# Where the redone steps get their rows, how wide they are spread, split powers in the first 8 tiles, and 11 warm-up rounds instead of 12

## The chip, the cores and the metric

The kernel runs on one core of a Trainium2 chip. The core has five engines with a queue of instructions each: TensorE (PE, with its weight loads as PEld), VectorE (DVE), ScalarE (ACT), GpSimd (POOL) and SyncE (SP), which here issues the DMAs. Each engine works its queue in order and waits on semaphores that others raise. The metric is the device time of one execution in microseconds (us).

## The reference, cut to what matters

```python
x = x + conv_block(ln_c(x)) + transposed conv_block(...)        # both equal per token: no mixing of tokens
t = tokens(x)                                                   # (4, 16384, 128)
Wx = ln(t) @ W.T                                                # "w_x"
Wx = batchnorm(Wx)                                              # mean and variance over all 65536 tokens
yt = sigmoid(Wx[:, t] + yt @ V.T)                               # for t = 0 ... 16383, yt starts at 0
out = t + y
# conv_block per token: t=ln0(x); a=t+Wout@silu(ln1(t)); k=relu(Wkey@whiten(ln2(a)))**2
#                       out=a+sigmoid(Wrecep@..)*(Wvalue@k)
```

There are 4 sequences of 16384 tokens with 128 channels. Everything up to `Wx` is computed per token; the batch normalization needs all tokens; the recurrence is serial in the token.

## The kernel before, in words

**Two stages.** The first, `phase1`, works through NT = 128 tiles of 512 tokens. It is a software pipeline: in step m every engine does its part for tiles m, m-1, ... m-10. Steps 0 to 14 are written out, then comes a loop of 4 steps per turn, then the rest up to step 137, where the pipeline drains. Each tile's x' (the block's output) and w_x (its product with the centred W') are stored to DRAM.

**The powers.** Layer norm needs 1/sqrt(variance). POOL computes it as a power, 8 columns at once: in step m the 4 columns of LN0 of tile m together with the 4 of LN1 of tile m-1 (`rs_a`, L934 and L938), later the 8 of LN2 and of the last norm (`rs_b`, L957 and L965). The first norm's power of tile m therefore waits for the statistics of LN1 of tile m-1 (`aggr1_ok`). The way round is: power (POOL) -> `shift0` (DVE L618) -> `xn` (ACT L838) -> times g0, plus b0 (POOL L949, L952) -> statistics of LN1 (DVE L556, L562) -> the next power. The last two tiles' powers of the last norm are taken alone (4 columns, L962) and spread by diagonals (DVE L699), a product with ones (PE L492) and DVE L706. The factors of every tile are also stored as rows in `rs_rows`.

**Setting up.** At the start DVE scales the row of g0 (L693, waits for the DMA of `ln0_rows`), and PE and DVE prepare products of the weights in two parts: PE L475 to L477, DVE L578 to L582 (`prepare_products`, in step 1), PE L480 to L483, DVE L586 to L592 (`prepare_halves`, in step 2).

**The recurrence stage.** The tokens of a sequence are cut into 256 columns of L = 64 consecutive tokens, and step s computes token s of all 1024 columns at once, in 4 groups of 256 columns. A column needs the last state of the column before it. That one is found by warm-up rounds over the last WARM = 12 tokens of each column (the influence of the start fades), and at the end DVE L776 to L786 compare the states with those that the rounds gave; if any differs by more than 2^-21, the whole recurrence is done token by token. A round or step is, for each group, PE L496 (V times y, two passes), DVE L726 (plus w_x times scale, in PSUM), ACT L885 (sigmoid). POOL L983 adds y to x', SP stores it and loads x' and w_x 18 steps ahead (`SLOTS`). The last 12 steps' w_x lie in `tail`.

**Redone steps.** For 17 steps (`REDO`: 19, 21, ... 51) w_x isn't loaded. It is computed again: `spread` (PE L509) puts the stored row of factors on all partitions, 4 products of 256 columns with a picked row, DVE L741 (`scaled`) multiplies x' by it, and PE L526 multiplies by `wfs_T`, which is W' times the batch-norm scale, ahead of PE L527 (V times y). The rows are fetched after `phase1` (SP L346), and split into two halves of precision by DVE L756 and L760 in steps 1 and 2 of the recurrence. W' is turned by PE in step 2, copied by DVE and scaled over a diagonal in step 3, multiplied by PE in step 6, and copied by DVE in step 8.

## Time and profile before

| | us |
|---|---|
| median of 3 runs | 1541.49 (1541.41 to 1543.02) |
| the profiled execution | 1542.79 |
| its span, first to last instruction | 1541.0 |

| stretch of the span | what runs there |
|---|---|
| 0 to 60 | the pipeline fills |
| 60 to 1268 | 9.95 us for each tile, PE busy all the time |
| 1268 to 1335 | the pipeline drains, batch norm |
| 1335 to 1358 | warm-up rounds |
| 1358 to 1397 | steps 0 to 17 |
| 1397 to 1503 | steps 18 to 51, every other one redone |
| 1503 to 1541 | the last 12 steps, POOL's last sums, the comparison |

PE is busy for 1481.9 us (96% of the span), DVE 88%, ACT 87%, POOL 73%. The span is the time between the first and the last instruction; the time of the execution holds 1.8 us more.

### The profile page before, as it was taken

The page shows a single profiled execution, that of the slowest core. Times are in us where ns is not written, and L with a number is a line of the kernel's source. Part 1 is how long each engine was busy: PE and PEld are TensorE (multiplying, and loading weights), DVE is VectorE, ACT ScalarE, POOL GpSimd, SP SyncE. Part 2 cuts the span into 40 slices and gives each one's busy share as a digit, 9 for nine tenths or more (in the row PEclk, how much of TensorE's full clock was granted, in tenths as well). Part 3 has the DMA queues.
Part 4 walks back from the last instruction along what each step waited for, and adds up shares of the span by engine and source line. Part 5 has one row for each costly group of instructions (what it writes and reads, how often), then busy time and mean ns, then how long its engine had stood idle before and what let it go on. Part 6 is the DMA issues. An engine that isn't in the chain of part 4 may idle for free.

```text
span 1541.0 us, 33330 instructions
## 1 busy us (share of the span) xinstructions
PE 1481.9 (96%) x6592; PEld 1026.0 (67%) x6592; DVE 1360.2 (88%) x5724; ACT 1339.1 (87%) x2742; POOL 1132.6 (73%) x1055
## 2 busy tenths in 40 slices
PE   4999999999999999999999999999999999889995
PEld 2666666666666666666666666666666666467783
DVE  4799999999999999999999999999999986796549
ACT  3899999999999999999999999999999987576555
POOL 5777777777777777777777777777777773269888
PEclk9999999999999999999999999999999999999998
DMA  2345455554555555554555555666665553699997
GB/s 95 126 142 160 159 157 164 164 163 151 156 156 156 161 164 164 158 152 159 154 156 163 164 163 177 206 209 212 212 200 191 183 178 125 236 337 418 418 405 290
DMA packets 126949, 296.73 MB, mean 193 GB/s; under 512 B 21620, under 2 KB 21748, under 8 KB 126904
## 3 DMA queue, kind: packets, MB, share of 16 engines
q1 hardware_dynamic: 126184, 295.39, 58.1%
q10 hardware_dynamic: 720, 0.86, 0.2%
q8 instruction: 14, 0.23, 0.1%
q14 instruction: 31, 0.25, 0.1%
HBM read 194.98 MB, written 101.20 MB: 192 GB/s over the span
## 4 chain that ended last, share of the span: by engine, by line
PE 92%; DVE 2%; ACT 2%; issue 1%; POOL 1%; DMA 0%; SPq 0%; DVEq 0%; POOLq 0%; ACTq 0%
PE bank L415 28%; PE bank L394 11%; PE bank L399 10%; PE bank L401 10%; PE bank L400 10%; PE bank L406 7%; PE bank L465 7%; PE bank L496 6%; PE bank L526 2%; PE bank L527 2%; ACT tail L885 1%; PE bank L509 1%; DVE ln_rows L776 1%; POOL rs_a L938 0%; DMA arena<-rs_rows 0%
## 5 line engine op out<-in xcount | busy, mean ns | idle before, releaser
L415 PE MATMUL bank<-arena,value_T 128*128 128x512 f32 x1024 | 481.4, 592 | 0.4 <-DVE arena L687 0.4
L949 POOL TENSOR_TENSOR arena<-arena,ln_rows 128x512 f32<-128x512 f32 x128 | 165.0, 1289 | 240.4 <-ACT arena L838 240.4
L556 DVE BATCH_NORM_STATS2 st<-arena 128x6 f32<-128x128 f32 x1536 | 317.1, 273 | 8.3 <-POOL arena L952 8.3
L399 PE MATMUL bank<-y_hi,key_lo 128*128 128x512 f32 x512 | 324.0, 633 | 0.0
L415 PEld LDWEIGHTS bank<-arena,value_T 128*128 128x128 f32 x1024 | 183.9, 190 | 133.9 <-issue 122.6
L394 PE MATMUL bank<-ident,arena 128*128 128x128 f32 x1536 | 233.7, 275 | 13.7 <-ACT arena L845 12.0
L838 ACT ACTIVATE arena<-arena,shift,rs_a 128x128 f32<-128x128 f32 x512 | 209.8, 482 | 21.1 <-DVE shift L618 18.9
L394 PEld LDWEIGHTS bank<-ident,arena 128*128 128x128 f32 x1536 | 188.3, 143 | 51.5 <-ACT arena L845 15.5
L938 POOL TENSOR_TENSOR rs_a<-veps_a,neg_half 128x8 f32<-128x8 f32 x129 | 211.4, 1639 | 14.5 <-POOL veps_a L934 6.6
L965 POOL TENSOR_TENSOR rs_b<-veps_b,neg_half 128x8 f32<-128x8 f32 x130 | 214.2, 1647 | 10.3 <-POOL veps_b L957 0.2
L845 ACT ACTIVATE arena<-arena,shift,rs_a 128x128 f32<-128x128 f32 x512 | 210.0, 483 | 4.4 <-DVE shift L632 4.4
L401 PE MATMUL bank<-y_hi,key_hi 128*128 128x512 f32 x512 | 201.9, 394 | 0.0
L400 PE MATMUL bank<-y_lo,key_hi 128*128 128x512 f32 x512 | 201.6, 394 | 0.0
L952 POOL TENSOR_TENSOR arena<-arena,ln_rows 128x512 f32<-128x512 f32 x128 | 165.0, 1289 | 10.1
L945 POOL TENSOR_TENSOR arena<-arena 128x512 f32<-128x512 f32 x128 | 164.1, 1282 | 7.0 <-PE bank L465 4.8
L556 DVE BATCH_NORM_STATS2 ste<-bank 128x6 f32<-128x128 f32 x512 | 114.1, 285 | 42.6 <-PE bank L394 39.3
L406 PEld LDWEIGHTS bank<-small_T,arena 128*128 128x128 f32 x1024 | 136.2, 194 | 15.0 <-ACT arena L866 4.3
L829 ACT ACTIVATE y_hi<-arena 128x512 fp32r<-128x512 f32 x128 | 80.8, 631 | 74.5 <-issue 52.2
L406 PE MATMUL bank<-small_T,arena 128*128 128x128 f32 x1024 | 138.0, 279 | 2.7 <-ACT arena L866 2.6
L400 PEld LDWEIGHTS bank<-y_lo,key_hi 128*128 128x128 f32 x512 | 98.2, 192 | 60.8 <-issue 60.3
L399 PEld LDWEIGHTS bank<-y_hi,key_lo 128*128 128x128 f32 x512 | 97.7, 191 | 60.9 <-issue 60.4
L465 PE MATMUL bank<-arena,wf_T 128*128 128x512 f32 x254 | 130.1, 593 | 1.2 <-DVE arena L611 1.2
(155 smaller groups left out, 3061.9 us busy)
## 6 DMA issues: line engine op xcount, KB each, us to landing
arena<-rs_rows SPq DMA_DIRECT2D x130, 512.0 KB, 4.9
arena<-in_x_t SPq DMA_DIRECT2D x128, 256.0 KB, 4.7
arena<-in_x_c SPq DMA_DIRECT2D x128, 256.0 KB, 5.2
x_prime<-arena SPq DMA_DIRECT2D x128, 256.0 KB, 2.1
w_x<-arena SPq DMA_DIRECT2D x128, 256.0 KB, 4.9
ahead<-x_prime SPq DMA_DIRECT2D x40, 512.0 KB, 6.3
out<-ahead SPq DMA_DIRECT2D x40, 512.0 KB, 7.2
arena<-x_prime SPq DMA_DIRECT2D x24, 512.0 KB, 8.6
```

What stands on the lines that cost most here:

```text
L394: mm = pe.transpose(bank[:, j * C:(j + 1) * C], tile[:, j * C:(j + 1) * C], ident[:, :])
L399: pe.matmul(bank, lo, m_hi, start=True, stop=False)
L400: pe.matmul(bank, hi, m_lo, start=False, stop=False)
L401: return pe.matmul(bank, hi, m_hi, start=False, stop=True)
L406: mm = pe.matmul(bank[:, j * C:(j + 1) * C], tile[:, j * C:(j + 1) * C], weights, start=True, stop=True)
L415: return pe.matmul(p_kv[:, :], value_T[:, j * C:(j + 1) * C], hid[j], start=(j == 0), stop=(j == HB - 1))
L465: pe.matmul(p_wx[:, :], wf_T[:, :], xp[n6 % 2], start=True, stop=True).then_inc(wx_mm, 1)
L556: s_ = dve.bn_stats(st[k][:, 6 * j:6 * j + 6], tile[:, j * C:(j + 1) * C])
L838: s_ = act.activation(xn[:, j * C:(j + 1) * C], x_tok[n0 % 2][:, j * C:(j + 1) * C], ACT.Identity, bias=shift0[:, j:j + 1], scale=rs_a[n0 ...
L845: s_ = act.activation(u[:, j * C:(j + 1) * C], t0[n1 % 2][:, j * C:(j + 1) * C], ACT.Identity, bias=shift1[:, j:j + 1], scale=rs_a[(n1 + P ...
L938: pool.tensor_tensor(rs_a[n0 % 2][:, :], veps_a[:, :], neg_half[:, :], ALU.pow).then_inc(rs_a_ok, 1)
L965: pool.tensor_tensor(rs_b[:, 0:2 * BLK], veps_b[:, :], neg_half[:, :], ALU.pow).then_inc(rs_b_ok, 1)
```

## The change

- LN0's and LN1's powers are taken apart (4 columns each) in steps 0 to 7, LN0's first (`filling`).
- DVE's scaling of g0's row stands behind the first tile's LN0 statistics; POOL waits for it ahead of its first product, PE waits for the second part of the setting up only ahead of step 3's products.
- The rows' buffer is cleared by POOL in step 128 of `phase1`, the rows are fetched by SP in step 132, cast by ACT behind its last tile, and the second halves are subtracted by POOL behind its last power.
- W' is turned by PE at the end of `phase1`, copied by ACT, scaled by POOL as soon as the batch-norm scale is there, turned back by PE in step 2 and copied by DVE in step 4. The diagonal and one product go.
- `spread` is 2 products of 512 columns instead of 4 of 256.
- 11 warm-up rounds instead of 12; `TAIL` keeps the 12 steps' w_x where they were, and `REDO` stays the same.

```diff
-    WARM = 12
+    WARM, TAIL = 11, 12
+    FILL = 8
@@ SP
+            def load_rows():
+                sp.wait_ge(rows_zero, 1)
+                raw = rs_rows.rearrange("(n k c) -> n k c", k=2, c=N)
+                for t in range(TPS):
+                    first = TPS * REDO[0] + t + PAIR_B
+                    rows = raw[first:first + 2 * TPS * (len(REDO) - 1) + 1:2 * TPS, 1, :]
+                    for at in (0, SQ):
+                        sp.dma_start(rse_rows[t][at:at + len(REDO), :], rows).then_inc(rse_raw, 16)
+                if m == NT + 4:
+                    load_rows()
-            sp.wait_ge(rse_split, 1)
-            (the same four DMAs, behind the loop over the steps)
@@ PE
+                if is_tile(base, n3, 0):
+                    pe.wait_ge(dve_prep, 13)
-            pe.wait_ge(dve_prep, 13)
             phase1(pe, step)
...
+            pe.wait_ge(relu_ok[1], NT)
+            pe.transpose(banks[4][:, 0:C], wf_T[:, :], ident[:, :]).then_inc(wf_turned, 1)
@@ spread
-                for g in range(G):
-                    at = g * CH % N
-                    mm = pe.matmul(rse_spread(i, g), row_pick[:, i:i + 1].to_broadcast([RP, C]), rse_parts[g * CH // N][:, at:at + CH],
-                                   start=True, stop=True)
+                for t in range(TPS):
+                    mm = pe.matmul(banks[4 + 2 * (i % 2) + t][:, :], row_pick[:, i:i + 1].to_broadcast([RP, C]),
+                                   rse_parts[t], start=True, stop=True)
@@ PE, steps of the recurrence
                 if s == 2:
-                    pe.transpose(banks[6][:, 0:C], wf_T[:, :], ident[:, :]).then_inc(wf_turned, 1)
-                if s == 6:
-                    pe.wait_ge(diag_ok, 2)
-                    pe.matmul(banks[7][:, 0:C], wf[:, :], diag[:, :], start=True, stop=True).then_inc(wfs_mm, 1)
+                    pe.wait_ge(wf_scaled, 1)
+                    pe.transpose(banks[7][:, 0:C], wf[:, :], ident[:, :]).then_inc(wfs_mm, 1)
@@ DVE
+                    if filling(base, n1):
+                        wait(dve, rs_0_ok, base + n1 + 1)
+                    else:
+                        wait(dve, rs_a_ok, base + n1 + 1)
...
+                if is_tile(base, n0, 0):
+                    prepare_rows()              # waits for rows_ready, scales g0_row
-                if s == 1:
-                    dve.wait_ge(rse_raw, 16 * 2 * TPS)
-                    (2 casts of the rows)
-                if s == 2:
-                    (2 subtractions)
-                if s == 3:
-                    dve.wait_ge(wf_turned, 1)
-                    dve.tensor_copy(wf[:, :], banks[6][:, 0:C]).then_inc(diag_ok, 1)
-                    dve.tensor_scalar(diag[:, :], ident[:, :], bn_scale[:, 0:1], None, ALU.mult).then_inc(diag_ok, 1)
-                if s == 8:
+                if s == 4:
                     dve.wait_ge(wfs_mm, 1)
                     dve.tensor_copy(wfs_T[:, :], banks[7][:, 0:C]).then_inc(wfs_ok, 1)
@@ ACT, behind phase1
+            act.wait_ge(rse_raw, 16 * 2 * TPS)
+            act.wait_ge(hid_mm[3], NT)
+            for t in range(TPS):
+                act.activation(rse_parts[t], rse_rows[t], ACT.Copy).then_inc(rse_cut, 1)
             (the last two tiles' w_x, the sigmoid's table)
+            act.wait_ge(wf_turned, 1)
+            act.wait_ge(kv_mm, NT)
+            act.activation(wf[:, :], banks[4][:, 0:C], ACT.Copy).then_inc(wf_ok, 1)
@@ POOL, step
+                if filling(base, n0):
+                    wait(pool, aggr_ok["0"], base + n0 + 1)
+                    (veps_a, then the power of LN0, 4 columns) -> var_0, rs_0_ok
+                    wait(pool, aggr_ok["1"], base + n0 - PAIR_A + 1)
+                    (veps_a, then the power of LN1, 4 columns) -> var_a, rs_a_ok
...
+                if is_tile(base, n0, NT):
+                    pool.memset(ln0_rows[:, :], 0.0).then_inc(rows_zero, 1)
@@ POOL, behind phase1
-            pool.memset(ln0_rows[:, :], 0.0).then_inc(rse_split, 1)
+            pool.wait_ge(rs_b_ok, NT + PAIR_B)
+            for t in range(TPS):
+                pool.wait_ge(rse_cut, t + 1)
+                wait(pool, rse_split, t)
+                pool.tensor_tensor(rse_parts[t][SQ:RP, :], rse_rows[t][SQ:RP, :], rse_parts[t][SQ:RP, :].bitcast(f32),
+                                   ALU.subtract).then_inc(rse_split, 1)
             (the power of the batch norm)
+            pool.wait_ge(bn_ready, 1)
+            pool.wait_ge(wf_ok, 1)
+            pool.tensor_tensor(wf[:, :], wf[:, :], bn_scale[:, 0:1].to_broadcast([C, C]), ALU.mult).then_inc(wf_scaled, 1)
```

POOL's queue at steps 0 and 1 of the pipeline, before (up to step 1's product); `rs_a` holds the powers of both norms, L949 and L952 are the product and the sum with the rows of LN0:

```order
L934 TENSOR_TENSOR veps_a<-mv_a,eps_a 128x8 [waits aggr0_ok,dve_prep,pool_prep]
L938 TENSOR_TENSOR rs_a<-veps_a,neg_half 128x8 [waits var_a]
L949 TENSOR_TENSOR arena<-arena,ln_rows 128x512 [waits xn_ok]
L952 TENSOR_TENSOR arena<-arena,ln_rows 128x512 [waits xg_ok]
L934 TENSOR_TENSOR veps_a<-mv_a,eps_a 128x8 [waits rs_a_ok,aggr1_ok,aggr0_ok]
L938 TENSOR_TENSOR rs_a<-veps_a,neg_half 128x8 [waits var_a]
L949 TENSOR_TENSOR arena<-arena,ln_rows 128x512 [waits t0_ok,xn_ok]
```

The same place of POOL's queue after the change:

```order
L949 TENSOR_TENSOR veps_a<-mv_a,eps_a 128x4 [waits aggr0_ok]
L953 TENSOR_TENSOR rs_a<-veps_a,neg_half 128x4 [waits var_0]
L955 TENSOR_TENSOR veps_a<-mv_a,eps_a 128x4
L957 TENSOR_TENSOR rs_a<-veps_a,neg_half 128x4 [waits var_a]
L979 TENSOR_TENSOR arena<-arena,ln_rows 128x512 [waits xn_ok,dve_prep]
L982 TENSOR_TENSOR arena<-arena,ln_rows 128x512 [waits xg_ok]
L949 TENSOR_TENSOR veps_a<-mv_a,eps_a 128x4 [waits rs_a_ok,aggr0_ok]
L953 TENSOR_TENSOR rs_a<-veps_a,neg_half 128x4 [waits var_0]
L955 TENSOR_TENSOR veps_a<-mv_a,eps_a 128x4 [waits aggr1_ok]
L957 TENSOR_TENSOR rs_a<-veps_a,neg_half 128x4 [waits var_a]
```

LN0's power no longer waits for `aggr1_ok`; LN1's does, and stands between it and the product.

POOL's queue at the end of `phase1`, before; `rs_b` are the last two tiles' powers, `bn_small` is the batch norm's:

```order
L962 TENSOR_TENSOR rs_b<-veps_b,neg_half 128x4 [waits turned,var_b]
L945 TENSOR_TENSOR arena<-arena 128x512 [waits wx_mm,xp_stored1,xp_tr,xt_ok,rkv_ok]
L957 TENSOR_TENSOR veps_b<-mv_b,eps_b 128x8 [waits rs_b_ok,aggre_ok,aggr2_ok]
L962 TENSOR_TENSOR rs_b<-veps_b,neg_half 128x4 [waits turned,var_b]
L971 MEMSET ln_rows 128x1024
L973 TENSOR_TENSOR bn_small<-bn_small,neg_half 128x1 [waits bn_dve]
```

and after (`value_T` is where `wf`, the turned W', lies):

```order
L987 TENSOR_TENSOR veps_b<-mv_b,eps_b 128x8 [waits rs_b_ok,aggre_ok,aggr2_ok]
L992 TENSOR_TENSOR rs_b<-veps_b,neg_half 128x4 [waits turned,var_b]
L1007 TENSOR_TENSOR y_hi<-ln_rows,y_hi 17x512 [waits rse_cut,rs_b_ok]
L1007 TENSOR_TENSOR y_lo<-ln_rows,y_lo 17x512 [waits rse_split,rse_cut]
L1011 TENSOR_TENSOR bn_small<-bn_small,neg_half 128x1 [waits bn_dve,rse_split]
L1014 TENSOR_TENSOR value_T<-value_T,bn_scale 128x128 [waits wf_ok,bn_ready]
```

In place of one clearing there are two subtractions behind the last power, and the scaling of W' behind the batch norm's.

DVE's queue from the last warm-up rounds to step 18, before (4 rows of L726 are one round or step; `y_hi` and `y_lo` hold the rows of the redone steps here):

```order
L726 SCALAR_TENSOR_TENSOR bank<-tail,bn_scale,bank 128x256 x44
L726 SCALAR_TENSOR_TENSOR bank<-ahead,bn_scale,bank 128x256 x8
L756 CAST y_hi<-ln_rows 49x512
L756 CAST y_lo<-ln_rows 49x512
L726 SCALAR_TENSOR_TENSOR bank<-ahead,bn_scale,bank 128x256 x4
L760 TENSOR_TENSOR y_hi<-ln_rows,y_hi 17x512
L760 TENSOR_TENSOR y_lo<-ln_rows,y_lo 17x512
L726 SCALAR_TENSOR_TENSOR bank<-ahead,bn_scale,bank 128x256 x4
L764 COPY value_T<-bank 128x128
L765 TENSOR_SCALAR value_T<-ident,bn_scale 128x128
L726 SCALAR_TENSOR_TENSOR bank<-ahead,bn_scale,bank 128x256 x20
L768 COPY value_T<-bank 128x128
```

and after:

```order
L746 SCALAR_TENSOR_TENSOR bank<-tail,bn_scale,bank 128x256 x40
L746 SCALAR_TENSOR_TENSOR bank<-ahead,bn_scale,bank 128x256 x20
L777 COPY value_T<-bank 128x128
L746 SCALAR_TENSOR_TENSOR bank<-ahead,bn_scale,bank 128x256 x20
L746 SCALAR_TENSOR_TENSOR bank<-arena,bn_scale,bank 128x256 x32
```

Four instructions of the first steps became one copy behind step 4, and there are 4 rows fewer of `tail` for the round that is gone.

## Rows read from the trace of the kernel before

**Rows 1.** The page: the chain that ended last, by engine.
```profile
PE 92%; DVE 2%; ACT 2%; issue 1%; POOL 1%; DMA 0%; SPq 0%; DVEq 0%; POOLq 0%; ACTq 0%
```

**Rows 2.** Busy time by stretch: PE, PEld, DVE, ACT, POOL; clock, DMA share, GB/s.
```profile
60.00:1268.00 1208.00, 1207.95 (x5464) 826.80 (x5462) 1138.31 (x5084) 1136.46 (x2308) 912.93 (x849) 1.00 0.54 169
...
1360.00:1380.00 20.00, 15.13 (x61) 11.69 (x61) 18.76 (x35) 12.11 (x29) 17.19 (x14) 0.91 0.81 284
...
1411.00:1500.00 89.00, 89.00 (x405) 71.33 (x406) 44.24 (x116) 52.38 (x117) 76.71 (x63) 1.00 1.02 413
```

**Rows 3.** Timeline (start, length, engine, line): setting up, 10 to 21 us.
```profile
10.05 0.63 PE L477 MATMUL bank<-small_T,arena 128*128 128x128 f32 x2
...
11.33 0.66 DVE L578 COPY arena<-bank 128x512 f32<-128x512 f32 x1
...
20.00 0.86 DVE L556 BATCH_NORM_STATS2 st<-arena 128x6 f32<-128x128 f32 x4
```

**Rows 4.** Timeline of steps 2 to 4 of the filling pipeline, 24 to 45 us.
```profile
24.41 1.65 POOL L938 TENSOR_TENSOR rs_a<-veps_a,neg_half 128x8 f32<-128x8 f32 x1
...
28.01 1.26 POOL L949 TENSOR_TENSOR arena<-arena,ln_rows 128x512 f32<-128x512 f32 x1 [1.96 <-ACT arena L838]
...
30.86 1.65 POOL L965 TENSOR_TENSOR rs_b<-veps_b,neg_half 128x8 f32<-128x8 f32 x1
...
32.76 1.64 POOL L938 TENSOR_TENSOR rs_a<-veps_a,neg_half 128x8 f32<-128x8 f32 x1
...
41.16 1.64 POOL L938 TENSOR_TENSOR rs_a<-veps_a,neg_half 128x8 f32<-128x8 f32 x1
...
44.38 0.76 PE L399 MATMUL bank<-y_hi,rec_lo 128*128 128x512 f32 x1 [1.52 <-DVE y_lo L628]
```

**Rows 5.** Timeline: a power of 4 columns in the drain.
```profile
1321.10 1.02 POOL L962 TENSOR_TENSOR rs_b<-veps_b,neg_half 128x4 f32<-128x4 f32 x1
```

**Rows 6.** Timeline: the last powers' diagonals, 1328 to 1331 us.
```profile
1328.45 0.95 POOL L971 MEMSET ln_rows<- 128x1024 f32 x1
...
1328.54 0.95 DVE L699 TENSOR_SCALAR arena<-ident,rs_b 128x128 f32<-128x128 f32 x1
...
1330.08 0.69 DVE L706 TENSOR_TENSOR arena<-arena,bank 128x512 f32<-128x512 f32 x1
```

**Rows 7.** Timeline: steps 0 to 10 of the recurrence.
```profile
1358.53 1.70 ACT L885 ACTIVATE ahead<-bank,bn_bias 128x256 f32<-128x256 f32 x4 [0.15 <-DVE bank L726]
1360.38 1.70 ACT L885 ACTIVATE ahead<-bank,bn_bias 128x256 f32<-128x256 f32 x4 [0.15 <-DVE bank L726]
...
1366.95 1.74 DVE L760 TENSOR_TENSOR y_lo<-ln_rows,y_lo 17x512 fp32r<-17x512 f32 x1
...
1383.89 1.27 ACT L885 ACTIVATE arena<-bank,bn_bias 128x256 f32<-128x256 f32 x3 [0.15 <-DVE bank L726]
```

**Rows 8.** Timeline of PE: a redone step, and 512-column products of the same number type.
```profile
64.12 0.47 PE L399 MATMUL bank<-y_hi,rec_lo 128*128 128x512 f32 x1
64.42 0.39 PE L400 MATMUL bank<-y_lo,rec_hi 128*128 128x512 f32 x1
...
1413.44 0.70 PE L526 MATMUL bank<-ahead,value_T 128*128 128x256 f32 x2
...
1417.09 0.50 PE L509 MATMUL bank<-y_hi,row_pick 49*128 49x256 f32 x2
...
1417.75 0.48 PE L496 MATMUL bank<-ahead,small_T 128*128 128x256 f32 x1
```

**Rows 9.** Timeline: POOL's sums in the redone steps and at the end, and DVE there.
```profile
1438.61 5.14 POOL L983 TENSOR_TENSOR arena<-arena 128x512 f32<-128x512 f32 x4 [1.03 <-ACT arena L885]
...
1509.62 24.56 POOL L983 TENSOR_TENSOR ahead<-ahead,tail 128x512 f32<-128x512 f32 x20
...
1525.21 9.25 DVE L776 TENSOR_TENSOR ln_rows<-tail,zero_warm 128x256 f32<-128x256 f32 x1 [0.64 <-ACT tail L885]
```

**Rows 10.** Timeline of SP: its last load of x'.
```profile
1504.70 0.33 SPq L315 DMA_DIRECT2D ahead<-x_prime  x1
```

64 lines of the change are left out of this document (35 added, 29 removed).

## The prediction

> **What bounds the kernel now.** I read the page's chain first: it lies on PE for 92% of the span [rows 1]. An average like this says nothing of single stretches, so the busy times by stretch come next [rows 2]. From 60 to 1268 us PE is busy for 1207.95 of 1208 us at full clock, and the change touches nothing there: these 1208 us stay. Three stretches are left. Up to 60 us the timeline shows a chain that goes round through POOL, DVE and ACT [rows 3, 4]. Around 1328 us the last two tiles' powers wait on DVE [rows 6]. In the recurrence PE is busy for only 15.13 of the 20 us from 1360 to 1380, with the clock at 0.91, and for all of 1411 to 1500 [rows 2]; there DMA's share is 1.02, so the DMA engines are as full as PE, and the chain's verdict has to be held against that.
>
> **The filling pipeline.** A step takes 8.35 us (24.41 to 32.76) and then 8.40 us [rows 4]: the power of 8 columns 1.65, 1.95 until `xn` is there and the product starts at 28.01, the product and the sum together 2.6, the other norms' power 1.65 from 30.86, and some 0.5 us of small sums. A power of 4 columns takes 1.02 us [rows 5]. After the change LN0's is alone in this round, 0.63 us shorter; LN1's (0.3 + 1.02) fits into the 1.95 in which POOL waits for `xn`. That is 0.63 us for each of steps 3 and 4.
>
> Steps 0 to 2 gain more, since there is no other norm's power yet and LN0's power no longer stands behind LN1's statistics: it runs beside them. What is late next is DVE, with the setting up. The copy L578 started at 11.33 but its product ended at 10.68 (10.05 + 0.63) [rows 3]; with DVE ahead of time it starts about 0.6 us sooner, and all behind it too, up to the statistics of tile 2, which go from 20.00 to 19.4. Those take 0.86 us, with their means 1.4 (estimate: four means at half the price), LN1's statistics of tile 1 behind them again 1.4: tile 2's `shift0` can go at 22.2. Before, it went when the power of 24.41 ended, at 26.06 [rows 4]. That is 3.9 us, and with steps 3 and 4 it is 3.9 + 2 x 0.63 = 5.2 us. DVE's earlier start (the scaling of g0's row goes behind the first statistics) and PE's later wait lie under this. The first f32r product of PE, which waited for the power of 41.16, comes at 39.2 instead of 44.38. From there on PE and ACT set the pace, steps 5 to 7 add nothing, and everything up to 1268 us is 5.2 us earlier. Bounds: 3.2 if LN1's way still holds every step (5 x 0.63), 6.2 if steps 5 to 7 gain half of theirs too.
>
> **The drain.** The clearing (0.95 us [rows 6]) goes to step 128, where POOL has nothing to do. SP's four DMAs of 34 KB go ahead of step 133, where SP waits for DVE anyway; ACT's two casts (about 0.6 us each) go into 8 us in which it waits. I cost these at nothing: SP's and ACT's gaps cover them, and if the rows landed more than 8 us late, ACT would hold up the last two tiles' w_x by what is over.
>
> The subtractions are another thing. POOL starts them when its last power ends, at 1328.5, and at that moment DVE starts the second four diagonals (L699). Before, the first of those four took 0.95 us instead of about 0.27, and ended as POOL's clearing did, 1328.45 to 1329.40 [rows 6]; L776 took 9.25 us beside POOL's sums [rows 9]; L760 took 1.74 us beside one of them [rows 7]. So such a DVE instruction waits while POOL's runs. A subtraction of 512 columns costs POOL about 1.28 us (5.14 / 4 [rows 9]); if the two alternate with the four diagonals, both are waited for: 2 x 1.28 less the 0.68 that the clearing cost, 1.9, and I take 2.0 with the hand-overs. L706 (1330.08) stands behind the diagonals on DVE and all of the batch norm behind it, so the end moves by the same. Bounds: 0 (DVE's four go through first) to 2.5.
>
> The Trainium skill says the same of the place ("SBUF — State Buffer", section Who interferes with whom): VectorE and GpSimd share a pair of ports, whoever issues first has it for the whole instruction, and the other is blocked fully. By that rule DVE, if it issues first, waits for at most the two subtractions, 1.9 us again; without the rule the sum would have 0 here. The 0.95 us agree with it.
>
> **Warm-up.** One round less. Rounds and steps follow each other at 1.85 us (1358.53 to 1360.38 [rows 7]): 1.9 us, bounds 1.8 to 2.2. PE's slow start in the first rounds stays.
>
> **The first steps of the recurrence.** From step 0 (1358.53) to step 10 (1383.89) it takes 25.36 us [rows 7]; ten steps at 1.85 are 18.5. So DVE's four instructions, the wait for them and the low clock behind it cost 6.8 us. They go; one copy of 128x128 on DVE and one product on PE stay (about 0.3 us each, mostly hidden). 6.6 us, bounds 6.0 to 6.9. POOL's scaling of W' (POOL waits for the first state for more than 20 us there) costs nothing.
>
> **The spread.** From its first product to the next step's it is 1417.75 - 1417.09 = 0.66 us for 4 x 256 columns [rows 8]. Two products of 512 columns: the first 0.30 to the next start (64.12 to 64.42), the second 0.25 like the others of this kind, 0.56 together. 0.10 us, 17 times: 1.7 us. The columns are the same 1024; what goes is the price of two starts. Bounds: 0.02 each (only the columns count) to 0.2, so 0.4 to 3.4.
>
> **Sum.** -5.2 + 2.0 - 1.9 - 6.6 - 1.7 = -13.4 us. The profiled execution took 1542.79 us, so it would take 1529.4; the median of the runs lies 1.3 us lower, 1541.49, so 1528.1 us.
>
> **Does the gain reach the end?** POOL's sums do: they run behind each other at 24.56 / 20 = 1.23 us [rows 9], 2.46 us for a step, while a step without redoing takes 1.85. In steps 0 to 18 POOL falls behind by 19 x 0.61 = 11.6 us. It catches up in the redone steps: a pair of steps takes 6.17 us, in which POOL idled 1.03 with sums of 1.28; at 1.23 it gains 6.07 - 4.92 = 1.15 us a pair, so it needs 10 of the 17 pairs. The last 12 steps are POOL's again, before and after. So what is saved ahead of step 51 counts in full.
>
> **Rivals.**
> 1. *The DMA engines hold the redone steps.* For: their share is 1.02 at 413 GB/s from 1411 to 1500 [rows 2]; while w_x is still loaded, a pair moves 5 x 0.52 MB, 6.3 us, and PE's pair will take 6.07. Against: SP's last load goes out at 1504.70 [rows 10] and POOL reads it in its last pair of sums, 1534 [rows 9]; 20 us of slack are more than the 10 saved here. If they held, the recurrence would keep its length: -5.2 + 2.0 - 1.9 = -5.1, 1536.4 us.
> 2. *The filling gains only the shorter power*, 3.2 us, because the setting up or ACT is later than I read: 1530.1 us. With DVE's steps falling further behind it is like 1531.
> 3. *DVE's diagonals go through ahead of the subtractions:* the 2.0 us don't come, 1526.1 us.
> 4. *Slower: 11 rounds don't suffice.* The comparison at the end then finds a difference above 2^-21 = 4.8e-7, and 16384 tokens are done one by one, each PE, DVE and ACT in turn, about 1 us (estimate, a round's three instructions at small width): some 16000 us more. It decides as soon as one of 131072 values is over. Against: a round shrinks a difference by the sigmoid's slope, at most 1/4 and about 1/5 here; 1/5 to the tenth power of a start of 0.1 is 1e-8, and 0.1 / 4^10 = 1e-7 still lies below.
> 5. *The change doesn't do what it says:* the casts still wait in step 1 because the rows come late; then 6.6 shrinks. The order rules this out, DVE has none of them there.
>
> **How the numbers follow.** My forecast (everything within its bounds) 60%; rival 2 12%; rival 3 13%; rival 1 9%; rival 4 1%; 5% for something that is neither, most of it small (a stall such as code loading that comes or goes elsewhere). The bounds together: best -6.2 + 0 - 2.2 - 6.9 - 3.4 = -18.7, worst -3.2 + 2.5 - 1.8 - 6.0 - 0.4 = -8.9; not all turn out the same way, so the range is 1523.5 to 1534.0 us. About 0.2% (3 us) is what a measurement can tell from no change. Faster 0.96, within 0.02, slower 0.02.
>
> **What would show it.** After: POOL's LN0 power at about 36.6 instead of 41.16, and the first f32r product of PE at 39.2 instead of 44.38. A second and third L699-like diagonal of over 1 us beside POOL's L1007. Sigmoids of steps 0 to 10 at 1.85 us each without a gap. Spread to next step 0.56 instead of 0.66 us. POOL idle in the last pairs of redone steps; if it never idles there, its sums bound the stage and part of the gain is lost. Waits of DVE L761 or POOL L1022 for DMA would speak for rival 1. A span over 1534 us without these, or the tokens one by one, would make the prediction wrong.

## The result

The changed kernel takes 1532.41 us in the median of 4 runs (1532.00 to 1533.36), against 1541.49 us: 9.1 us less. The ratio on record is 0.9933, with a 95% interval of 0.9917 to 0.9949; the two medians by themselves give 0.9941, inside it. The kernel is faster by more than its interval, and by less than 1%. The forecast was 13.4 us less. The time lies 4.3 us above the 1528.1 us of the sum, inside the range. The profiled execution took 1532.42 us, its span 1530.6 us, 10.4 us less than the profiled span before. (The execution profiled before happened to be 1.3 us above its median, this one is at its median: 1.3 of the 4.3 us are that, 3.0 us are missing in the sum.)

The page of the changed kernel: GB/s in 40 slices of the span, and the chain by engine.

```profile
GB/s 105 120 165 166 158 154 153 155 164 165 159 151 160 155 158 165 165 155 153 158 154 164 165 156 175 208 211 211 220 206 173 179 177 145 180 366 409 416 409 346
...
PE 93%; DVE 2%; ACT 2%; DMA 1%; issue 1%; POOL 1%; ACTq 0%; SPq 0%; DVEq 0%; POOLq 0%
```

Against [rows 1] DMA's share of the chain has gone from 0% to 1%. The 409 to 416 GB/s of the last full slices, from about 1378 to 1492 us, are not new: the page before has 405 to 418 there. What the chain holds of DMA at the drain are the small stores of the turned rows and the load behind them (start, length):

```profile
1312.41 3.76 DMA rs_rows<-rs_turn
1316.19 4.60 DMA arena<-rs_rows
```

In the kernel before, only the load is in it, with 4.59 us. At the start the chain now also holds the weights' transfer, 5.65 us up to PE's first product.

The two spans are cut at four instructions that both kernels have: DVE's aggregation of the BatchNorm parts of the first 122 tiles (3.4 us long, near 1306), PE's first warm-up product, PE's first product of step 0, and POOL's last block of 20 sums. The stretches between them add up to the 10.4 us. Each figure is of one execution:

| stretch | before | after | difference | forecast |
|---|---|---|---|---|
| start to the aggregation | 1312.45 | 1306.96 | -5.5 | -5.2 |
| to the first warm-up product (the drain) | 22.91 | 26.31 | +3.4 | +2.0 |
| warm-up rounds | 23.70 | 22.30 | -1.4 | -1.9 |
| step 0 to POOL's last block | 150.56 | 143.69 | -6.9 | -6.6 - 1.7 |
| POOL's last block to the end | 31.38 | 31.34 | 0.0 | 0 |

The filling pipeline in the changed kernel (timeline: start, length, engine, line), the rows that answer to [rows 3] and [rows 4]:

```profile
8.43 0.80 PE L490 MATMUL bank<-small_T,center 128*128 128x128 f32 x2 [8.43 <-DMA value_T<-in_value]
...
11.47 0.69 DVE L595 COPY arena<-bank 128x512 f32<-128x512 f32 x1 [2.28 <-PE bank L492]
...
20.06 0.86 DVE L569 BATCH_NORM_STATS2 st<-arena 128x6 f32<-128x128 f32 x4
...
22.90 0.16 DVE L638 SCALAR_TENSOR_TENSOR shift<-mv_a,rs_a 128x4 f32<-128x4 f32 x1
...
29.55 1.01 POOL L953 TENSOR_TENSOR rs_a<-veps_a,neg_half 128x4 f32<-128x4 f32 x1
...
37.26 1.01 POOL L953 TENSOR_TENSOR rs_a<-veps_a,neg_half 128x4 f32<-128x4 f32 x1
...
39.84 0.76 PE L412 MATMUL bank<-y_hi,rec_lo 128*128 128x512 f32 x1 [0.82 <-DVE y_lo L648]
```

A step of the fill now takes 7.71 us (29.55 to 37.26) instead of 8.35 to 8.40, as worked out. LayerNorm 0's power stands at 37.26, not 36.6, and the first f32r product at 39.84, not 39.2: the whole of it is 0.6 us late, because the copy L595 started at 11.47, 0.14 us later than before and not 0.6 us sooner. DVE was there ahead of time, as forecast, and waited 2.28 us for PE, which waited for the weights' last transfer until 8.43 (7.76 before, in both cases the wait of PE's first product). Counted from that product, the copy comes after 3.04 us instead of 3.57. So some 0.5 us of the forecast gain are there, and a later transfer hid them. Over the twelve executions in the document with the powers apart, PE's first product starts between 7.91 and 8.51 and its first f32r product between 38.16 and 39.84; the one shown here is the latest. Why the transfer is later than 7.76 in all of them is open.

The drain, timeline of DVE and POOL in the changed kernel:

```profile
1320.87 0.69 DVE L628 TENSOR_TENSOR arena<-bank,arena 128x512 f32<-128x512 f32 x1 [4.71 <-DMA arena<-rs_rows]
...
1324.01 3.96 DVE L719 TENSOR_SCALAR arena<-ident,rs_b 128x128 f32<-128x128 f32 x8
...
1325.02 1.26 POOL L1007 TENSOR_TENSOR y_hi<-ln_rows,y_hi 17x512 fp32r<-17x512 f32 x1
1326.43 1.25 POOL L1007 TENSOR_TENSOR y_lo<-ln_rows,y_lo 17x512 fp32r<-17x512 f32 x1
...
1327.88 0.68 DVE L726 TENSOR_TENSOR arena<-arena,bank 128x512 f32<-128x512 f32 x1
```

and the same places in the kernel before, DVE alone:

```profile
1324.42 0.69 DVE L611 TENSOR_TENSOR arena<-bank,arena 128x512 f32<-128x512 f32 x1 [2.78 <-DMA arena<-rs_rows]
...
1327.56 2.38 DVE L699 TENSOR_SCALAR arena<-ident,rs_b 128x128 f32<-128x128 f32 x8
```

Counted from the aggregation, the sum L628 (L611 before) is released after 13.91 us instead of 11.97: +1.94. From there to the first late sum (L726; L706 at 1330.08 [rows 6]) it takes 7.01 us instead of 5.66: +1.35. The rest to the first warm-up product is 5.38 against 5.28. The 1.35 us are the subtractions beside the diagonals, as forecast in kind. The 1.94 us are a wait for DMA that the prediction does not have.

### The profile page after: what moved, and what is told of

Same layout as the page of the kernel before. It is cut to its first block, busy times and chain, and to the rows that moved or that the text cites. A ratio compares the mean times of both kernels' runs of the same rounds, so it can differ in the third digit from the quotient of the medians.

```text
span 1530.6 us, 33257 instructions
## 1 busy us (share of the span) xinstructions
PE 1478.6 (97%) x6549; PEld 1020.2 (67%) x6549; DVE 1351.4 (88%) x5714; ACT 1337.9 (87%) x2741; POOL 1136.3 (74%) x1074
## 4 chain that ended last, share of the span: by engine, by line
PE 93%; DVE 2%; ACT 2%; DMA 1%; issue 1%; POOL 1%; ACTq 0%; SPq 0%; DVEq 0%; POOLq 0%
PE bank L428 28%; PE bank L407 11%; PE bank L412 10%; PE bank L414 10%; PE bank L413 10%; PE bank L419 7%; PE bank L480 7%; PE bank L512 6%; PE bank L539 2%; PE bank L540 2%; ACT tail L901 1%; PE bank L524 1%; DVE ln_rows L785 1%; DMA value_T<-in_value 0%; DMA arena<-rs_rows 0%
## 5 line engine op out<-in xcount | busy, mean ns | idle before, releaser
L966 POOL TENSOR_TENSOR rs_a<-veps_a,neg_half 128x8 f32<-128x8 f32 x121 | 197.9, 1636 | 13.8 <-POOL veps_a L962 6.6
```

Of the source, the lines that this page charges most:

```text
L966: pool.tensor_tensor(rs_a[n0 % 2][:, :], veps_a[:, :], neg_half[:, :], ALU.pow).then_inc(rs_a_ok, 1)
```

## The experiments

The executions of one kernel differ by up to 5.6 us (0.4 to 5.6 by kernel), so each edit is read from its own stretch in the trace, and the ratios stand beside it. All edits are to the changed kernel.

**Rows fetched as 16 and 1.**

```diff
-                for t in range(TPS):
-                    first = TPS * REDO[0] + t + PAIR_B
-                    rows = raw[first:first + 2 * TPS * (len(REDO) - 1) + 1:2 * TPS, 1, :]
-                    for at in (0, SQ):
-                        sp.dma_start(rse_rows[t][at:at + len(REDO), :], rows).then_inc(rse_raw, 16)
+                first = TPS * REDO[0] + PAIR_B
+                for i, n in ((0, 16), (16, len(REDO) - 16)):
+                    a = first + 2 * TPS * i
+                    rows = raw[a:a + 2 * TPS * n, 1, :].rearrange("(i t) c -> i t c", t=2 * TPS)[:, 0:TPS, :]
+                    for at in (0, SQ):
+                        sp.dma_start(ln0_rows[at + i:at + i + n, 0:TPS * N].rearrange("p (t c) -> p t c", t=TPS), rows)...
```

> The changed kernel with the rows of the redone steps fetched as 16 rows and 1 row (two transfers of 16 x 2 x 512 numbers, two of 1 x 2 x 512) in place of four transfers of 17 rows. Theory (one DMA engine carries all of a 17-row transfer and stands about 3 us behind the others, so the last pair's turned rows, stored behind it, land late): the load of the last pair's rows is issued 1.5 to 1.8 us after the first store instead of 4.8, the last shifted sum of DVE (released at 1320.87 in the changed kernel) is released 1.7 to 2.1 us earlier, the trickle at 25 GB/s around 1311 to 1313.5 is gone, and the span ends 1.5 to 2.0 us earlier, near 1528.8. Rival (SyncE's issue of four more transfers pushed the tail load and a store of W x back by 2 us into the way of the turned rows): as many transfers are issued at the same place, so nothing moves, span 1530.6.

Timeline of SyncE in the changed kernel:

```profile
1303.89 1.57 SPq L332 DMA_DIRECT2D ln_rows<-rs_rows  x4
1305.88 0.35 SPq L338 DMA_DIRECT2D tail<-w_x  x1
...
1311.38 1.32 SPq L307 DMA_DIRECT2D rs_rows<-rs_turn  x4
...
1316.19 0.36 SPq L313 DMA_DIRECT2D arena<-rs_rows  x1
```

and with 16 and 1 rows:

```profile
1302.68 2.29 SPq L333 DMA_DIRECT2D ln_rows<-rs_rows  x4
1305.40 0.35 SPq L339 DMA_DIRECT2D tail<-w_x  x1
...
1310.18 1.32 SPq L307 DMA_DIRECT2D rs_rows<-rs_turn  x4
...
1312.99 0.36 SPq L313 DMA_DIRECT2D arena<-rs_rows  x1
```

The load of the last pair's rows (`arena<-rs_rows`), which waits for the four small stores of the turned rows to land, goes out 2.81 us after the first of them instead of 4.81 (2.87 before: 1316.87 to 1319.74). The expectation had 1.5 to 1.8 us, which was too little. Where that time goes is seen in the bytes moved, 13 us in slices of 0.325 us, changed kernel (1303 to 1316):

```profile
GB/s 3 208 372 227 88 139 353 378 290 151 176 25 63 38 0 25 82 328 416 416 384 391 359 69 25 25 25 25 27 54 28 29 25 271 397 164 52 25 13 0
```

and with 16 and 1 rows (1302 to 1315):

```profile
GB/s 57 391 347 25 151 202 315 340 302 120 233 278 82 139 95 151 265 252 302 403 366 347 132 0 0 0 0 3 3 28 4 0 164 384 259 25 50 252 265 227
```

After the tail's load, at 359 to 416 GB/s, the changed kernel moves 25 to 29 GB/s (54 in one slice) for nine slices, about 3 us. That is a sixteenth of 400: one DMA engine that works off what is queued on it while fifteen have nothing left. In the trace's DMA records this stretch consists of packets of 2048 bytes that start 84 ns apart, one at a time, and of the small stores. With 16 and 1 rows there are zeros in its place. The small stores stand behind that. The Trainium skill has the rule that explains it ("DMA: Bandwidth & Descriptors", section Why a DMA increments its semaphore by 16 and not by 1): a transfer issued from SyncE is split over the largest number of engines up to 16 that divides the slowest dimension of both sides. 17 rows give one engine, 16 rows give 16, and the run agrees. The four transfers of 17 x 2048 bytes together are 5.6 us at 25 GB/s (an estimate from these numbers).

The stretch from the aggregation to the first warm-up product is 24.49 us instead of 26.31, the span 1528.5 us, and the ratio 0.9932 (0.9915 to 0.9949). The rival is out: as many transfers were issued at the same place, for 0.7 us longer. The kernel before fetched its rows in the same shape, from 1333 on, when the load of the last pair's rows (issued at 1319.74) had landed.

One execution could not carry this, as the drain differs between executions. All of them together do: from the aggregation to DVE's sum it takes 13.51 to 15.29 us in the six that fetch 17 rows (changed, late subtractions, spreads of 256, 12 rounds, powers in one step, DVE's work back), and 11.68 to 12.34 us in the seven with 16 and 1 rows.

**Subtractions late.** POOL's two subtractions go behind its product with the BatchNorm scale.

```diff
-            for t in range(TPS):
-                pool.wait_ge(rse_cut, t + 1)
-                wait(pool, rse_split, t)
-                pool.tensor_tensor(rse_parts[t][SQ:RP, :], ..., ALU.subtract).then_inc(rse_split, 1)
             pool.wait_ge(bn_dve, 6)
...
             pool.tensor_tensor(wf[:, :], wf[:, :], bn_scale[:, 0:1].to_broadcast([C, C]), ALU.mult).then_inc(wf_scaled, 1)
+            (the same four lines here)
```

> The changed kernel with POOL's two subtractions (17 x 512 each) behind its product with the BatchNorm scale instead of ahead of its last BatchNorm power. Theory (they hold up DVE's eight diagonals): the eight diagonals take 2.4 us instead of 3.96, the first sum behind them starts 1.4 to 1.6 us earlier, and the span ends 1.3 to 1.6 us earlier, near 1529.2. Rival (the diagonals are slow for another reason, such as TensorE's lower clock or the casts of ACT): they still take 3.9 us and the span stays at 1530.6. A second cost is possible: in the warm-up rounds the subtractions could hold up DVE's sums; then the rounds lose what the diagonals gain.

```profile
1321.79 1.85 DVE L719 TENSOR_SCALAR arena<-ident,rs_b 128x128 f32<-128x128 f32 x8
1325.04 0.69 DVE L726 TENSOR_TENSOR arena<-arena,bank 128x512 f32<-128x512 f32 x1 [1.40 <-issue]
```

The rows above are DVE's timeline in this run; PE's at the same place:

```profile
1319.49 2.04 PE L480 MATMUL bank<-arena,wf_T 128*128 128x512 f32 x2 [3.09 <-DVE arena L628]
1321.32 1.91 PE L477 MATMUL bank<-arena,wf_T 128*128 128x512 f32 x2
...
1323.03 3.10 PE L506 MATMUL bank<-arena,ones 128*128 128x512 f32 x4
```

Half hit, half miss. The eight diagonals take 1.85 us, even less than before (2.4 was expected), so the subtractions did hold them up, for 2.1 us. But the sum behind them comes only 0.6 us sooner, since it now idles 1.40 us. The profile names no releaser. What runs until then is PE: two products with W' (two instructions each) in 2.04 and 1.91 us, then the products with ones that spread the diagonals and that the sum reads, four instructions in 3.10 us. From 1319.49 to 1325.04 the granted clock is 0.50, and PE had waited 3.09 us for the late rows ahead of it. Aggregation to first warm-up product: 25.61 us, span 1528.3, ratio 0.9932 (0.9915 to 0.9948). The subtractions at their new place, beside the first warm-up round, do not hold up DVE's sums there, which take 0.49 us each as those behind them do:

```profile
1331.56 1.26 POOL L1013 TENSOR_TENSOR y_lo<-ln_rows,y_lo 17x512 fp32r<-17x512 f32 x1
1331.72 0.49 DVE L746 SCALAR_TENSOR_TENSOR bank<-tail,bn_scale,bank 128x256 f32<-128x256 f32 x1 [2.12 <-PE bank L512]
```

**Both.** Both edits together.

> The changed kernel with both earlier edits: rows fetched as 16 and 1, and POOL's two subtractions behind its product with the BatchNorm scale. Counted from the start of the long aggregation of BatchNorm parts (1306.96 in the changed kernel) to the first warm-up product (1333.27 there, 26.31 us; 22.91 in the kernel before). Theory (the late rows cost 1.9 us and the held-up diagonals 1.4 us; the subtractions alone gave back only 0.6, because TensorE, at its lower clock after a longer wait for the late rows, was then what the sum waited for): 22.9 to 23.3 us, more than the sum of the two single gains (1.82 and 0.70 would leave 23.8), and the span ends 3.0 to 3.4 us before the changed kernel's, less what the start of the warm-up rounds varies (0.8 us either way). Rival (the two gains only add, since TensorE stays at its lower clock there): 23.8 us, span 2.5 us earlier.

```profile
1317.61 0.69 DVE L629 TENSOR_TENSOR arena<-bank,arena 128x512 f32<-128x512 f32 x1 [3.15 <-DMA arena<-rs_rows]
...
1320.76 1.85 DVE L720 TENSOR_SCALAR arena<-ident,rs_b 128x128 f32<-128x128 f32 x8
1321.93 1.88 PE L507 MATMUL bank<-arena,ones 128*128 128x512 f32 x4
1323.04 0.69 DVE L727 TENSOR_TENSOR arena<-arena,bank 128x512 f32<-128x512 f32 x1 [0.44 <-ACT arena L887]
```

The drain takes 23.11 us, 3.20 less than in the changed kernel, where the single gains were 1.82 and 0.70. The two losses stood in each other's shadow. The products with W' are as slow as before here (granted clock 0.51 from 1318.45 to 1321.93), but the products with ones, at a granted clock of 1.00, take 1.88 us for four instead of 3.10, and the late sum waits 0.44 us instead of 1.40. Why the lower clock lasted longer with the late rows is not shown. The span is 1525.5 us, 5.1 less than the changed kernel's, of which 1.7 are an earlier aggregation; median 1528.34 us, ratio 0.9901 (0.9885 to 0.9918). The drain of all kernels, in us from the aggregation:

| kernel | to DVE's sum released by DMA | from there to the late sum | from there to the first warm-up product | together |
|---|---|---|---|---|
| before | 11.97 | 5.66 | 5.28 | 22.91 |
| changed | 13.91 | 7.01 | 5.39 | 26.31 |
| rows 16 and 1 | 12.10 | 7.01 | 5.38 | 24.49 |
| subtractions late | 13.88 | 6.39 | 5.34 | 25.61 |
| both | 12.34 | 5.43 | 5.34 | 23.11 |

**Four spreads of 256 columns**, as before.

```diff
-                for t in range(TPS):
-                    mm = pe.matmul(banks[4 + 2 * (i % 2) + t][:, :], row_pick[:, i:i + 1].to_broadcast([RP, C]),
-                                   rse_parts[t], start=True, stop=True)
+                for g in range(G):
+                    at = g * CH % N
+                    mm = pe.matmul(rse_spread(i, g), row_pick[:, i:i + 1].to_broadcast([RP, C]), rse_parts[g * CH // N][:, at:at + CH],
+                                   start=True, stop=True)
```

> The changed kernel with each row spread by four products of 256 columns, as before, instead of two of 512. The prediction's price (0.10 us a redone step): 17 x 0.10 = 1.7 us slower, 1532.3. Theory after the result (a product takes the time of its columns either way, the pair of steps lasts 6.16 us in both kernels): the two spreads of a redone step take the same 0.65 us, the pair of steps 6.16 us, and the span is within 0.3 us of 1530.6.

PE with products of 256 columns:

```profile
1384.90 0.50 PE L525 MATMUL bank<-y_hi,row_pick 49*128 49x256 f32 x2
1385.24 0.39 PE L525 MATMUL bank<-y_lo,row_pick 49*128 49x256 f32 x2
1385.56 3.85 PE L512 MATMUL bank<-arena,small_T 128*128 128x256 f32 x16
```

and in the changed kernel with 512:

```profile
1383.47 0.50 PE L524 MATMUL bank<-y_hi,row_pick 49*128 49x512 f32 x1
1383.81 0.39 PE L524 MATMUL bank<-y_lo,row_pick 49*128 49x512 f32 x1
1384.12 3.85 PE L512 MATMUL bank<-arena,small_T 128*128 128x256 f32 x16
```

0.66 us to the next step's product against 0.65, 0.66 in the kernel before [rows 8]. From step 0 to POOL's last block it takes 143.76 us (1357.01 to 1500.77) against 143.69. Two starts more cost nothing that can be seen: the 0.07 us over 34 of them lie inside the 143.66 to 143.78 us that this stretch takes in all eleven other executions with the changed first steps. The span, 1532.1 us, looks 1.5 us longer, and that is the trap: this execution came to the aggregation 0.5 us later, and its last pair's rows landed later still (the drain took 27.69 us). So the fourfold form costs nothing that can be seen, whatever the total says; its ratio is 0.9937 (0.9919 to 0.9954).

**12 warm-up rounds** (`WARM, TAIL = 12, 12`).

> The changed kernel with 12 warm-up rounds instead of 11. Theory: a round costs 1.86 us once TensorE runs at its higher clock, so the span is 1.86 us longer, 1532.5; the 0.46 us that the warm-up rounds of the changed kernel lack against this price comes from the first rounds, which run at the lower clock for longer (4.8 us against 2.7), and stays with 12 rounds. Rival (a removed round is worth only 1.40 us): 1532.0.

24.35 us of rounds (1331.86 to 1356.21) against 22.30 with 11: 2.05 us. The span is 1531.2 us, 0.6 more than the changed kernel's, since this execution came to the aggregation 1 us sooner and its drain was 0.4 us shorter; the ratio is 0.9952 (0.9934 to 0.9969). A round at the higher clock lasts 1.86 us (the distance from ACT's sigmoids of one round to the next). What 11 or 12 rounds last beyond that goes with the clock at their start: the mean granted clock over the first 6 us from the first warm-up product, and the excess, are 0.50 and 2.66 us with 16 and 1 rows, 0.55 and 2.32 with late subtractions, 0.62 and 2.03 here, 0.66 and 1.84 in the changed kernel, 0.72 and 1.38 in the kernel before. Against the kernel before, the removed round gave 1.86 us, and 0.46 us went back to the lower clock; but over five executions with the warm-up rounds and the drain of the changed kernel (spreads of 256, this one, DVE's work back, powers in one step, the changed kernel itself) the excess runs from 1.41 to 2.54 us, so with one execution of the kernel before, 0.46 us is no more than that spread. The expectation's 4.8 and 2.7 us of lower clock were misread: a mean of 0.66 over 6 us is 4.1 us at half speed, and 0.72 is 3.4.

**Powers in one step** (`FILL = 0`).

> The changed kernel with the powers of LayerNorm 0 and 1 in one step for the first 8 pairs too, as before. Theory (the shorter power gives 0.65 to 0.7 us a step over the steps whose chain it holds, and at tile 2, whose shift waited for the whole power, 3 us): the first product of TensorE in f32r moves from 39.84 back to 43.5 to 44.2 (44.38 before, the rest being the setting up that the change leaves earlier), and the end of the loop and the span come 3.6 to 4.8 us later, near 1534.6 to 1535.2. Rival (ScalarE, busy without a gap from 45 us on, had taken the lead anyway, so an earlier start of the powers is given back): the product moves but the end moves by less than 2 us.

```profile
43.04 0.76 PE L412 MATMUL bank<-y_hi,rec_lo 128*128 128x512 f32 x1 [1.52 <-DVE y_lo L648]
...
1311.67 3.42 DVE L581 BATCH_NORM_AGGREGATE bn_mv<-bn_parts 128x2 f32<-128x732 f32 x1
```

Median 1537.52 us, ratio 0.9958 (0.9942 to 0.9975), span 1535.7. The product comes at 43.04, 3.2 us later than in the changed kernel; 43.5 to 44.2 was expected, so in these executions what is not the powers is worth 1.3 us of the 4.5 (44.38 to 39.84), not 0.6. From there the distance does not shrink. The start of ScalarE's gate of a tile (L866 before, L875 after; 128 of them):

| tile | 0 | 2 | 3 | 6 | 20 | 120 |
|---|---|---|---|---|---|---|
| before | 22.64 | 39.02 | 50.00 | 78.21 | 217.27 | 1212.47 |
| powers in one step | 21.28 | 37.70 | 47.96 | 76.16 | 215.24 | 1210.46 |
| changed | 19.26 | 35.19 | 45.03 | 72.67 | 211.90 | 1206.99 |

By these executions the powers apart are worth 2.0 us at tile 0, 2.5 at tile 2, 3.5 at tile 6, and that then stays for the whole stage. Not all of the growth is theirs: from tile 2 to tile 3 the time differs between executions by more than that. From tile 3 to tile 6 it takes 27.63 to 27.68 us in the twelve executions with the powers apart and 28.20 with powers in one step (28.21 before), so 0.5 us of growth are clear; 0.1 of it goes back by tile 8. The rival, that ScalarE had taken the lead by 45 us, is out: from tile 3 to tile 6 the steps take 9.4 us with powers in one step and 9.2 apart. The last 1.2 us to the aggregation (1311.67 against 1306.96 is 4.7) came between tile 120 and tile 127 of this execution (75.36 us against 74.16) and are not explained.

**DVE's work back in the first steps.** DVE computes the two halves a second time behind steps 1 and 2.

```diff
+                if s == 1:
+                    dve.wait_ge(rse_split, TPS)
+                    for t in range(TPS):
+                        dve.tensor_copy(rse_parts[t], rse_rows[t]).then_inc(rse_cut, 1)
+                if s == 2:
+                    for t in range(TPS):
+                        dve.wait_ge(rse_cut, TPS + t + 1)
+                        dve.tensor_tensor(rse_parts[t][SQ:RP, :], rse_rows[t][SQ:RP, :], ..., ALU.subtract).then_inc(rse_cut, 1)
```

> The changed kernel, in which DVE computes the two halves of the fetched rows a second time behind steps 1 and 2 (two copies of 49 x 512 and two subtractions of 17 x 512, as in the kernel before, with the same values as a result). Theory (these four instructions stand in the chain of every step): 0.8 + 1.4 + 1.7 + 1.7 = 5.6 us on DVE, of which the pair of steps hides 0.1 to 0.6, so the span is 5.0 to 5.6 us longer. From the first product of step 0 to POOL's last block 143.7 us become 148.7 to 149.3 (150.56 in the kernel before; what is left is the turning of W' and its diagonal). Rival (POOL, which lags behind and is caught up only after many pairs, sets the end, so that stalls of DVE in the first steps are hidden): under 2 us longer.

```profile
1354.31 1.99 PE L512 MATMUL bank<-ahead,small_T 128*128 128x256 f32 x8
...
1359.96 1.99 PE L512 MATMUL bank<-ahead,small_T 128*128 128x256 f32 x8 [1.80 <-ACT ahead L911]
1365.03 13.23 PE L512 MATMUL bank<-ahead,small_T 128*128 128x256 f32 x56 [3.08 <-ACT ahead L911]
...
1503.27 24.54 POOL L1032 TENSOR_TENSOR ahead<-ahead,tail 128x512 f32<-128x512 f32 x20
```

The rows are of PE and POOL. From step 0 to POOL's last block it takes 148.96 us, 5.27 more than 143.69; 5.0 to 5.6 was expected. Ratio 0.9952 (0.9935 to 0.9969). PE's two gaps of 1.80 and 3.08 us reach the end whole, so POOL's lag hides nothing of the first steps, as the prediction's catch-up said. What is left to the 6.86 us between the two kernels, the turning of W' and its diagonal, was not put back by itself.

**Filler ahead of the warm-up rounds.** 14, then 36, transposes of the identity, with both edits of the drain in the kernel.

```diff
             pe.transpose(banks[4][:, 0:C], wf_T[:, :], ident[:, :]).then_inc(wf_turned, 1)
+            pe.wait_ge(stats_ok["e"], NT)
+            for _ in range(14):
+                pe.transpose(banks[6][:, 0:C], ident[:, :], ident[:, :])
```

> As the kernel with both edits, with 14 transposes of the identity (128 x 128, into a bank that nothing reads) on TensorE behind the turning of W', so that it idles 1 us instead of 4 ahead of the warm-up rounds. Theory (the granted clock stands at 1.2 GHz for 3.1 to 6.0 us at the start of the warm-up rounds in the runs so far, because TensorE had idled 4 us ahead of them; that is the 1.4 to 2.7 us by which 11 or 12 rounds last longer than 1.86 us each): the clock stays at 2.4 GHz and the rounds last 20.5 to 20.9 us instead of 22.3, span 1.2 to 2.0 us shorter than with both edits alone. Rival (the clock falls for the thin work of the first rounds themselves, as TensorE waits for DVE and ScalarE in each): the low stretch stays, only later, and the gain is under 0.4 us. Second rival: the transposes stand in the way of the first warm-up product, up to 1 us slower.

```profile
1325.32 1.69 PE L512 MATMUL bank<-ident 128*128 128x128 f32 x14
1329.95 22.11 PE L516 MATMUL bank<-zero_warm,small_T 128*128 128x256 f32 x88 [2.94 <-ACT zero_warm L900]
```

> Rows as 16 and 1 and late subtractions, with 36 transposes of the identity behind the turning of W' instead of 14, which last 4.2 us by the 0.12 us of one and leave TensorE idle for about 0.3 us ahead of the warm-up rounds (2.94 us with 14, 4.46 with none). Theory (the clock falls to 1.2 GHz after TensorE's idle time, so without it the rounds start at 2.4 GHz): no low stretch, the rounds last 20.5 to 20.9 us instead of 22.0. Rival (the first rounds are too thin themselves, whatever stood ahead): a low stretch of 2.5 to 3.5 us comes all the same, and the rounds last 21.8 to 22.2 us.

```profile
1323.26 4.09 PE L512 MATMUL bank<-ident 128*128 128x128 f32 x36
1327.90 20.59 PE L516 MATMUL bank<-zero_warm,small_T 128*128 128x256 f32 x88 [0.54 <-ACT zero_warm L900]
```

With 14, TensorE still idles 2.94 us (1 us was meant) and nothing changes: 21.97 us of rounds, as without filler, ratio 0.9902 (0.9885 to 0.9918). Alone this run would have spoken for its rival, that the first rounds themselves bring the clock down. With 36 the idle time is 0.54 us and the rounds take 20.45 us, 11 x 1.86 to a hundredth. The busy times and the clock over the first 6 us, without filler and with 36 (PE, PEld, DVE, ACT, POOL, then the clock):

```profile
1328.38:1334.38 6.00, 6.00 (x19) 4.67 (x20) 3.68 (x8) 4.52 (x11) 2.30 (x2) 0.72 0.79 266
```

```profile
1327.90:1333.90 6.00, 6.00 (x26) 4.14 (x27) 4.98 (x12) 5.74 (x14) 2.30 (x2) 1.00 0.83 299
```

The same first rounds run at 2.4 GHz when TensorE worked ahead of them, and partly at 1.2 GHz when it idled. Median 1525.57 us, ratio 0.9891 (0.9873 to 0.9908).

**10 rounds**, with both edits of the drain and no filler (`WARM, TAIL = 10, 12`).

> Rows as 16 and 1, late subtractions, and 10 warm-up rounds instead of 11. The final states of the chain and of the warm-up differ by 2.0e-7 at most with 10 rounds by a calculation of the recurrence in single precision, under the bound of 4.8e-7 at which the kernel falls back to the serial chain. Theory: 1.86 us a round; the rounds last 20.1 us (10 x 1.86 and 1.5 of low clock), span 1.86 us less than with both edits alone, 1523.7 for an execution that starts alike, and 1526.5 as a median beside a kernel before of 1544.4. Rival (the states differ by more than the bound on the chip): the serial chain runs, many hundred us slower.

20.11 us of rounds (1328.70 to 1348.81), and no serial chain. Median 1525.43 us, ratio 0.9885 (0.9869 to 0.9902), span 1523.9.

**All four**, then with filler in the drain too: 13 transposes ahead of the last tile's turning and 10 ahead of the last but one product with W'.

> Rows as 16 and 1, late subtractions, 36 transposes of the identity ahead of the warm-up rounds, and 10 rounds. Theory (the gains of the last two kernels are independent: 10 x 1.86 = 18.6 us of rounds without a low stretch): the rounds last 18.6 us instead of 20.1 (10 rounds without the transposes) and 20.45 (11 with them), and the span is 1.5 us shorter than with 10 rounds alone, near 1522.3; ratio to the kernel before 0.987 to 0.988. Rival (with fewer rounds another wait ends last, such as the loads of W x and x'): 19.5 us or more.

> As the kernel of all four edits, with 13 and 10 more transposes of the identity in the two gaps of TensorE (1.64 and 1.3 to 1.5 us) ahead of the turning of the last tile and of the last but one product with W'. Theory (the low clock from about 1319 to 1322.5 stands in the chain to the last BatchNorm sums: two products with W' of 1.0 us take 1.8 to 1.9, the rows' products 1.3 instead of 1.06): it does not come, and from the start of the long aggregation to the first warm-up product it takes 0.6 to 1.2 us less than 23.1. Rival (DVE and POOL set this stretch, not TensorE): within 0.2 us of 23.1.

PE in the last of them:

```profile
1318.14 1.25 PE L428 MATMUL bank<-ident 128*128 128x128 f32 x10
1319.23 1.05 PE L491 MATMUL bank<-arena,wf_T 128*128 128x512 f32 x2
1320.13 1.02 PE L488 MATMUL bank<-arena,wf_T 128*128 128x512 f32 x2
```

The rounds take 18.60 us with all four (1329.49 to 1348.09), 10 x 1.86. With filler in the drain the products with W' are back at 1.05 and 1.02 us (1.81 and 1.91 with all four), but little of that reaches the end. The drain takes 22.36 us against 22.89, and 0.36 of the 0.53 us lie ahead of DVE's sum, where the rows' load landed sooner (11.68 us from the aggregation instead of 12.04). From that sum to the late one it takes 5.34 us instead of 5.51. So 0.17 us can be put down to TensorE's clock, which is what the rival had (DVE and POOL set this stretch); the drain is 0.74 us below 23.1, as expected by the number (0.6 to 1.2), but not by the mechanism. The span with all four was expected near 1522.3 us; it is 1523.3, as that execution came to the aggregation 1.0 us later than the one with 10 rounds. Spans 1523.3 and 1522.8 us; medians 1526.39 and 1524.64, ratios 0.9896 (0.9881 to 0.9911) and 0.9890 (0.9873 to 0.9907). Stretch by stretch the shorter rounds are there; in the totals these two cannot be told from each other, nor from the kernel with 10 rounds and no filler. All of them are faster than the kernel before by about 1.1%, and than the changed one by 6 to 8 us in the median.

## Why the prediction was right or wrong

The direction was right, and each of the five stretches was forecast to within 1.4 us; but of 13.4 us only 10.4 came, as three of them missed on the same side.

- **Filling, -5.2 forecast, -5.5 measured.** The shorter step (7.71 us) and tile 2's shift (22.90 instead of 26.06 [rows 4], 22.2 forecast) are there. The setting up did not bring its 0.6 us in this execution, as the copy waited for the weights' transfer. "Steps 5 to 7 add nothing" was wrong by some 0.4 us (tile 3 to tile 8). The close hit of the sum is partly luck: executions with the powers apart reach tile 8 between 90.6 and 92.5 us (97.88 before) and the aggregation between 1304.77 and 1307.45, which is 5.0 to 7.7 us less than the one execution before.
- **Drain, +2.0 forecast, +3.4 measured: "I cost these at nothing" is the step that failed.** The prediction covered SyncE's four transfers by SyncE's idle time and asked only whether the rows land in time for ACT. It did not ask what they leave on the DMA engines for the small stores behind them. That was 1.94 us in this execution (1.5 to 3.3 over the six with 17 rows), and the run with 16 and 1 rows gives back 1.82. The subtractions cost 1.35 us of the 2.0 forecast, inside the bounds: the diagonals take 3.96 us, 2.1 more than alone, but the clearing had cost 0.5 before (2.38 against 1.85), and not quite all of the rest reached the sum behind them. Rival 3, that the diagonals go through first, did not happen: 3.96 us for eight.
- **Warm-up, -1.9 forecast, -1.4 measured.** The round's price is right (1.86). The missing 0.5 us are "PE's slow start in the first rounds stays": it was 1.84 us here and 1.38 before. Whether the change made it longer is not shown, as it runs from 1.41 to 2.54 us in executions with the same rounds. The runs with filler show that what TensorE does ahead of the rounds decides whether it comes.
- **First steps, -6.6 forecast; with the spread -6.9 measured.** The four DVE instructions alone are worth 5.27 us, by the run that puts them back. POOL was in step again by 1440.60, some 8 pairs after the first redone step (10 were forecast), where it first idles, and it idles about 1 us a pair from there on, so what is saved ahead reaches the end; that step held too.
- **Spread, -1.7 forecast, 0 measured: the term is wrong.** 0.56 us was put together from f32r products of another place, 0.30 to the next start and 0.25 to the one behind; here the same distances are 0.34 and 0.31. By these rows the first start of a series and the change to the next kind of product cost something, a start inside the series does not. The prediction's own lower bound, "only the columns count", was the case. By the Trainium skill ("TensorE: Matmul & The Clock Gate", section Back-to-back issue gap) an isolated product takes its columns over the clock and some 2.5 ns; 34 starts would then be 0.09 us (an estimate by that page). The trace, with 0.07, does not speak against it, but cannot tell either from nothing.
- **Rival 1, the DMA engines hold the redone steps:** no. They move 409 to 416 GB/s there, and a pair still takes 6.16 us (1459.09 to 1465.25 by POOL's sums), 6.17 before, with POOL waiting for ACT and nobody for DMA. Rival 4, 11 rounds not enough: no, 10 are enough as well.

## What to carry over

Ask of every transfer that is moved not only who issues it and when it lands, but over how many DMA engines it is split and what small transfer stands behind it: 17 rows on one engine held up four stores of 1 KB by 2 us, 16 and 1 rows did not. When two losses lie in one chain, take both away before judging either; here they gave 1.8 and 0.7 us alone and 3.2 together. And with executions that differ by up to 5.6 us, read an edit of 1 us between two instructions of the trace on either side of it, never from the span.
